# A weights phase moved into the attention phase that stands before it

### Which function is being tuned?

```python
def _weight_fake_quant(w):
    scale = jnp.max(jnp.abs(w), axis=1, keepdims=True) / QMAX
    return jnp.clip(_ste_round(w / scale), -QMAX - 1.0, QMAX) * scale
...
x = x + _L0_attn_ref(_layernorm(x), ...)             # attention phase, all 64 batches
x = x + _L0_xattn_ref(_layernorm(x), ctx_1024)       # attention phase
x = x + _L0_ffn_ref(_layernorm(x), clip_x, clip_down, w_gate, w_up, w_down)  # 704 x 256 weights
x = x + _L1_attn_ref(_layernorm(x), Wq, bq, Wk, bk, Wv, bv, Wp, bp)          # 256 x 256
x = x + _L1_xattn_ref(_layernorm(x), ctx_1024, ctx_1024, Wq, Wk, Wv, Wp, focusing_factor)
x = x + _L1_ffn_ref(_layernorm(x), w_freq_real, w_freq_imag, bias)  # fft, product, ifft: one 256 x 256 matrix
```

### What was edited?

The weights phase is gone as a phase of its own. Its loads are issued by SyncE in units 1 to 11 of the attention phase, its quantisation is cut into 13 pieces that VectorE takes one to a unit in units 5 to 17, and its constants are made by GpSimd in units 3 to 5. Its 26 jobs of TensorE (three products, then turns) with their copies by ScalarE are put among the steps of the last unit, in four banks that the unit's front (projections) has left. All numbers of `AT` are new, and so is `PERIOD`. The diff, cut to its core:

```diff
+    LOAD_FROM = 1
+    QUANTISE_FROM = 5
-    AT = {"load_x": 1849, "load_xT": 1850, "stats0": 803, "rstd0": 2545, "rrow": 2918, "xnT": 2006,
...
-    PERIOD = 2800
+    AT = {"load_x": 0, "load_xT": 90, "stats0": 1248, "rstd0": 1531, "rrow": 2480, "xnT": 2882, "xbo": 4100,
+           "kabp": 3950, "kab": 3992, "ab": 4279, "ss": 4211, "arow": 4481, "rk": 4347, "kn": 4491,
+           "qgp": 4132, "qg": 4440, "vp": 4573, "vT": 5112, "ktr": 4926, "kT": 4970, "G": 5065,
+           "D": 4572, "U": 5026, "B0p": 5283, "B0": 5185, "U_out": 4991, "blocks_in": 5344,
+           "invert": 5759, "inverse_out": 6878, "inverse_in": 6970, "Zp": [7911, 8402, 8698],
...
+           "load_w": 5, "kept": 4103, "quantise": 4192,
+           "jp": [5403, 5623, 5843, 6063, 6283, 6503, 6723, 6943, 7163, 7383, 7603, 7823, 8043, 8263, 8483, 8703, 8923, 9143, 9363, 9583, 9803, 10023, 10243, 10463, 10683, 10903],
+           "je": [5513, 5733, 5953, 6173, 6393, 6613, 6833, 7053, 7273, 7493, 7713, 7933, 8153, 8373, 8593, 8813, 9033, 9253, 9473, 9693, 9913, 10133, 10353, 10573, 10793, 11013]}
+    PERIOD = 2938
...
+            def load_weights(u):
+                n = u - LOAD_FROM
+                if n in (0, 1):
+                    dst, w = ((gate, A["L0_ffn_w_gate"]), (up, A["L0_ffn_w_up"]))[n]
...
+                if n in (3, 4, 5, 6, 7):
+                    for name in list(turned)[2 * (n - 3):2 * (n - 3) + 2]:
+                        sp.dma_start(square[name][:, :, :], turned[name].rearrange("(k p) d -> p k d", p=P)
+                                     ).then_inc(s_lw, 16)
...
+            def job_out(n):
+                def step(u):
+                    if u < UNITS - 1:
+                        return
+                    if n == 0:
+                        act.wait_ge(s_kc, 10)
+                    act.wait_ge(s_jp, n + 1)
+                    jobs[n][1](act, job_banks[n % JOB_BANKS]).then_inc(s_je, 1)
+                return step
...
+            def quantise(u):
+                which, stage = divmod(u - QUANTISE_FROM, 4)
...
+                if stage == 0:
+                    dve.wait_ge(s_lf[which], 16 * many)
+                    for m, j0, j1 in parts:
+                        dve.tensor_reduce(scale[0:m, j0:j1], w[0:m, j0:j1, :], axis=AX_X, op=ALU.max,
+                                          apply_absolute_value=True).then_inc(done, 1)
...
+            def job(n):
+                def step(u):
+                    if u < UNITS - 1:
+                        return
+                    if n == 0:
+                        pe.wait_ge(s_U, NT * B)
+                        pe.wait_ge(s_B0, B)
+                        pe.wait_ge(s_lw, 16 * OTHERS)
+                        for q, last in zip(s_qs, (12, 12, 6 + ND + 1)):
+                            pe.wait_ge(q, last)
+                    if n >= JOB_BANKS:
+                        pe.wait_ge(s_je, n - JOB_BANKS + 1)
+                    if n == 10:
+                        pe.wait_ge(s_je, 2)
+                    jobs[n][0](pe, job_banks[n % JOB_BANKS]).then_inc(s_jp, 1)
+                return step
...
-def phase_weights(nc, A, K):
...
-        phase_attention(nc, A, x2, xn3, K.ident, K.peak)
         keep_weights(sb, K)
-        clear_semaphores(nc, numbers)
-        phase_weights(nc, A, K)
+        phase_attention(nc, A, K, x2, xn3)
         clear_semaphores(nc, numbers)
```

More of the change, by code:

```diff
@@ L39, in rows, with phase_attention @@
     return dram[bass.ds(b, 1), :, :].rearrange("o (t p) d -> p (o t) d", p=P)
-def phase_attention(nc, A, x2, xn3, ident, peak):
+def phase_attention(nc, A, K, x2, xn3):
     CH = 2
@@ L54, in phase_attention @@
     PITCH = NB * (BLK * P + BLK)
+    ident, peak = K.ident, K.peak
+    LOAD_FROM = 1
+    QUANTISE_FROM = 5
     RX = 4
@@ L57, in phase_attention @@
     R3 = 3
-    AT = {"load_x": 1849, "load_xT": 1850, "stats0": 803, "rstd0": 2545, "rrow": 2918, "xnT": 2006,
[L60 to L63, removed]
[3 rows of a table removed]
-           "x1": 8772, "load_ctx": 9649, "cxm": 8444, "cxc": 10496, "ctr": 9094, "cT": 9175,
[3 rows of a table removed]
-    PERIOD = 2800
+    AT = {"load_x": 0, "load_xT": 90, "stats0": 1248, "rstd0": 1531, "rrow": 2480, "xnT": 2882, "xbo": 4100,
[3 rows of a table added]
+           "invert": 5759, "inverse_out": 6878, "inverse_in": 6970, "Zp": [7911, 8402, 8698],
[3 rows of a table added]
+           "load_ctx": 7321, "cxm": 8536, "cxc": 8574, "ctr": 9134, "cT": 9178, "tr": 9508,
[3 rows of a table added]
+           "load_w": 5, "kept": 4103, "quantise": 4192,
+           "jp": [5403, 5623, 5843, 6063, 6283, 6503, 6723, 6943, 7163, 7383, 7603, 7823, 8043, 8263, 8483, 8703, 8923, 9143, 9363, 9583, 9803, 10023, 10243, 10463, 10683, 10903],
+           "je": [5513, 5733, 5953, 6173, 6393, 6613, 6833, 7053, 7273, 7493, 7713, 7933, 8153, 8373, 8593, 8813, 9033, 9253, 9473, 9693, 9913, 10133, 10353, 10573, 10793, 11013]}
+    PERIOD = 2938
     with ExitStack() as ctx:
@@ L161, in phase_attention @@
         idle = sb("idle", [P, 1])
+        square = {n: sb(n, [P, ND, D]) for n in ("wq", "wk", "wv", "wp", "xq", "xk", "xv", "xp", "wr", "wi")}
+        dft = sb("dft", [P, 3, ND, D])
+        gate = sb("gate", [P, NI, D])
+        up = sb("up", [P, NI, D])
+        down = sb("down", [P, ND, I])
+        inv = sb("inv", [P, 2 * NI + ND])
+        t1 = sb("t1", [P, ND, D])
+        t2 = sb("t2", [P, ND, D])
         f0, f1, h, g_ = [[ctx.enter_context(nc.psum_tensor(f"a_{n}{p}", [P, 512], F32)) for p in range(CH)]
@@ L254, in phase_attention @@
         s_pk = sem("peak_part")
+        s_lf = sems(3, "ffn_loaded")
+        s_lw = sem("others_loaded")
+        s_kc = sem("kept_constants")
+        s_qs = [sem(f"quantising{n}") for n in range(3)]
+        s_jp = sem("job_product")
+        s_je = sem("job_out")
         WEIGHTS = 6 * ND + 8
@@ L264, in columns @@
             return ap.rearrange("p (b a c) -> p b a c", a=2, c=w)[:, :, odd, :]
+        tiles = [(j, min(P, I - j * P)) for j in range(NI)]
+        turned = {"wq": A["L1_attn_Wq"].rearrange("h e d -> (h e) d"), "wk": A["L1_attn_Wk"].rearrange("h e d -> (h e) d"),
+                  "wv": A["L1_attn_Wv"].rearrange("h e d -> (h e) d"), "wp": A["L1_attn_Wp"],
+                  "xq": A["L1_xattn_Wq"], "xk": A["L1_xattn_Wk"], "xv": A["L1_xattn_Wv"], "xp": A["L1_xattn_Wp"],
+                  "wr": A["L1_ffn_w_freq_real"], "wi": A["L1_ffn_w_freq_imag"]}
@@ new lines, in phase_attention @@
+        small = [(K.bp[:, 0, :], A["L1_attn_bp"]), (K.bf[:, 0, :], A["L1_ffn_bias"]),
+                 (K.bq[:, 0, :], A["L1_attn_bq"].rearrange("h e -> (h e)")),
+                 (K.bk[:, 0, :], A["L1_attn_bk"].rearrange("h e -> (h e)")),
+                 (K.bv[:, 0, :], A["L1_attn_bv"].rearrange("h e -> (h e)")),
+                 (K.clip[:, 0:1], A["L0_ffn_clip_x"]), (K.clip[:, 1:2], A["L0_ffn_clip_down"]),
+                 (K.focus[:, :], A["L1_xattn_focusing_factor"]), (K.rank[:, 0, :], A["rank"])]
@@ L266, in _ @@
+        OTHERS = len(turned) + 3 + len(small)
         @block.sync
         def _(sp):
+            def load_weights(u):
+                n = u - LOAD_FROM
+                if n in (0, 1):
+                    dst, w = ((gate, A["L0_ffn_w_gate"]), (up, A["L0_ffn_w_up"]))[n]
+                    sp.dma_start(dst[:, 0:NI - 1, :], w[0:(NI - 1) * P, :].rearrange("(k p) d -> p k d", p=P)
+                                 ).then_inc(s_lf[n], 16)
+                    sp.dma_start(dst[0:LASTI, NI - 1, :], w[(NI - 1) * P:I, :]).then_inc(s_lf[n], 16)
+                if n == 2:
+                    sp.dma_start(down[:, :, :], A["L0_ffn_w_down"].rearrange("(k p) d -> p k d", p=P)
+                                 ).then_inc(s_lf[n], 16)
+                if n in (3, 4, 5, 6, 7):
+                    for name in list(turned)[2 * (n - 3):2 * (n - 3) + 2]:
+                        sp.dma_start(square[name][:, :, :], turned[name].rearrange("(k p) d -> p k d", p=P)
+                                     ).then_inc(s_lw, 16)
+                if n in (8, 9, 10):
+                    c = n - 8
+                    sp.dma_start(dft[:, c, :, :], A["dft"][c, :, :].rearrange("(k p) d -> p k d", p=P)
+                                 ).then_inc(s_lw, 16)
+                    for dst, w in small[3 * c:3 * c + 3]:
+                        sp.dma_start(dst, w.partition_broadcast(P)).then_inc(s_lw, 16)
@@ L356, in _ @@
                       AT["load_xT"]: lambda u: load_xT(u) if u else None,
-                      AT["load_ctx"]: load_ctx,
+                      AT["load_ctx"]: load_ctx, AT["load_w"]: load_weights,
                       AT["U_out"]: U_out, AT["blocks_in"]: blocks_in, AT["inverse_out"]: inverse_out,
@@ L457, in scaled_maxima, with kept_constants @@
                                        ALU.mult).then_inc(s_nm, 1)
-            schedule({AT["rstd0"]: rsqrt(0), AT["rstd1"]: rsqrt(1), AT["rstd2"]: rsqrt(2),
+            def kept_constants(u):
+                if u == 3:
```

(236 more changed lines are left out.)

### Where does the old version spend its time?

The page is one execution under the profiler, slowest core; times in us unless marked ns, Lnnn a source line. Parts: engine busy times, 40 slices in busy tenths (PEclk is TensorE's granted clock), DMA queues, the critical chain, the costliest instruction groups (busy, mean ns, idle before and its releaser), DMA issues. The chain is left out here.

```text
span 1951.6 us, 31573 instructions; the slowest of 8 cores (1924.3 to 1951.6 us)
## 1 busy us (share of the span) xinstructions
PE 1615.0 (83%) x10072; PEld 1222.7 (63%) x10072; DVE 1294.2 (66%) x3593; ACT 962.4 (49%) x2447; POOL 677.5 (35%) x1576
## 2 busy tenths in 40 slices
PE   4799999999999999999963578884487888866747
PEld 4688888888888888888853234442355655534536
DVE  2467767767676667676653389997566666536684
ACT  2356556555555565555531478884133444434231
POOL 2565655655656556556420111111211111100101
PEclk9899999999999999999976799998689999976666
DMA  3243332332333333323215362221100110001000
GB/s 87 73 117 93 105 98 76 102 89 80 96 85 92 97 78 100 97 77 97 60 37 131 97 173 76 69 62 43 36 8 13 48 49 6 6 13 33 22 22 22
DMA packets 223316, 135.01 MB, mean 69 GB/s; under 512 B 77320, under 2 KB 221872, under 8 KB 223152
## 3 DMA queue, kind: packets, MB, share of 16 engines
q1 hardware_dynamic: 223152, 133.00, 24.7%
HBM read 92.58 MB, written 40.37 MB: 68 GB/s over the span
## 5 line engine op out<-in xcount | busy, mean ns | idle before, releaser
L828 PE MATMUL a_f<-a_xT,a_Wqgv 128*128 128x256 f32 x768 | 178.6, 382 | 0.5 <-ACT a_gT L501 0.4
L828 PEld LDWEIGHTS a_f<-a_xT,a_Wqgv 128*128 128x128 f32 x768 | 140.7, 190 | 23.5 <-issue 6.4
L1386 DVE SCALAR_TENSOR_TENSOR b_h<-b_u,b_su,b_si 128x512 f32<-128x512 f32 x192 | 134.0, 732 | 23.2 <-ACT b_si L1343 22.2
L1343 ACT ACTIVATE b_si<-b_g,b_sg 128x512 f32<-128x512 f32 x192 | 127.4, 683 | 42.1 <-PE b_g L1420 36.2
L1420 PE MATMUL b_g<-b_xT,k_wg 128*128 128x512 bf16 (+1 forms) x384 | 118.2, 390 | 31.5 <-ACT b_xT L1325 16.5
L611 DVE BATCH_NORM_STATS2 a_stats<-a_x 128x6 f32<-128x256 f32 x384 | 134.2, 411 | 11.5 <-POOL a_idle L390 6.7
L402 POOL TENSOR_TENSOR a_rstd<-a_mv,a_lneps 128x4 f32<-128x4 f32 x96 | 19.3, 201 | 323.5 <-DVE a_mv L619 307.6
L437 POOL TENSOR_TENSOR a_Xb<-a_Xb,a_outer 32x14 f32<-32x14 f32 (+6 forms) x448 | 114.0, 255 | 35.1
L433 POOL TENSOR_TENSOR a_outer<-a_Xb,a_Gb 32x14 f32<-32x14 f32 (+6 forms) x448 | 112.2, 250 | 35.3
L1420 PE MATMUL b_u<-b_xT,k_wu 128*128 128x512 bf16 (+1 forms) x384 | 116.4, 385 | 0.0
L1375 DVE TENSOR_REDUCE b_parts<-b_h 128x1 f32<-128x1024 f32 x96 | 114.9, 1198 | 0.0
(11 more groups left out here) (369 smaller groups left out, 4292.9 us busy)
## 6 DMA issues: line engine op xcount, KB each, us to landing
a_x<-in_x SPq DMA_DIRECT2D x64, 256.0 KB, 4.4
a_xT<-in_xT SPq DMA_DIRECT2D x64, 256.0 KB
xn_scratch<-a_xno SPq DMA_DIRECT2D x64, 256.0 KB, 2.3
b_x<-xn_scratch SPq DMA_DIRECT2D x32, 512.0 KB, 3.7
a_U_rows<-a_U SPq DMA_DIRECT2D x64, 128.0 KB, 1.8
a_N<-a_N_rows SPq DMA_DIRECT2D x32, 256.0 KB, 2.9
a_M<-a_M_rows SPq DMA_DIRECT2D x32, 256.0 KB, 3.4
h_scratch<-b_h SPq DMA_DIRECT2D x8, 768.0 KB, 6.5
```

The lines of the kernel that those rows point to most:

```text
L828: last = pe.matmul(bank[:, at:at + T], Wqgv[:, m, k, :], xT[s][:, k, :], start=k == 0, stop=k == ND - 1)
L1343: act.activation(si[n % BANKS][0:m, :], gate[n % BANKS][0:m, :], ACT.Silu, scale=sg[0:m, j:j + 1]).then_inc(s_si, 1)
L1386: dve.scalar_tensor_tensor(h[i % 2][0:m, j, :], up[t % BANKS][0:m, :], su[0:m, j:j + 1], si[t % BANKS][0:m, :], ALU.mult, ALU.mult).then_i ...
```

### How long did it take before?

| what | value |
|---|---|
| time, median of 3 runs (lowest to highest) | 1947.83 us (1947.36 to 1948.14) |
| the profiled execution | 1953.4 us; span of its slowest core 1951.6 us |
| spans of the 8 cores | 1924.3 to 1951.6 us |
| TensorE busy (matmuls) | 1615.0 us, 83% |
| VectorE, ScalarE, GpSimd busy | 1294.2, 962.4, 677.5 us |
| one unit of the attention phase | 84.9 us for three (first half product at 903.53, then at 988.43) |
| weights phase | from 1024.40 to 1078.81 us after the span's start |

### What was predicted before the run?

TensorE was taken to set the pace in the attention units, and engines waiting for one another to fill the weights phase. Sum: 1947.8 - 54.4 + 10 + 2 = 1905.4; predicted 1906 us, range 1895 to 1919.

### Did it help?

Faster: a run takes 2.3% less time than it did.

| what | before | after |
|---|---|---|
| time, median of 5 runs | 1948.14 us (from 1947.36) | 1908.08 us (from 1901.87) |
| undisturbed runs against each other | 1 | 0.9769 (95%: 0.9742 to 0.9797) |
| the profiled execution | 1953.4 us, slowest core 1951.6 | 1908.08 us, slowest core 1906.4 |
| spans of the 8 cores | 1924.3 to 1951.6 us | 1889.1 to 1906.4 us |
| next phase's first load, slowest core | 1078.81 us | 1042.11 us |

In two of the five runs after the change one die ran at a lower granted clock; the ratio leaves them out, and with it the time is about 1903 us: 45 us less.

The account below looks back on a forecast made before the run.

Parts of the forecast that it names:

- Loads, then quantisation, then products and turns: In the weights phase the engines wait for one another in this order; removing the phase takes away 54.4 us.
- about 42 us would go: Whole kernel: 54.4 us of weights phase removed, 10 us back for TensorE's work and 2 us for quantisation.
- The unit itself keeps its period: Attention units: all schedule numbers differ, but each engine's own steps keep their order, so the period should stay.
- The 2 us allowed for the quantisation: Attention units: quantisation spread over 13 units, about 1 us of VectorE in each; 2 us allowed in all.
- the 13.20 us that the prediction read from one stretch: Weights phase: VectorE's busy time in its stretch, most of it taken to be quantisation.
- the 28 of the prediction: Attention units: a unit taken as 28 us, of which VectorE idles about 8 us.
- About 10 us of the jobs are left on the path: Last attention unit: of TensorE's 19 to 20 us of products and turns, about 10 us still lengthen the path.
- 6 us of filled gaps and 3 us won by the clock: Last attention unit: some 6 us fill TensorE's gaps; some 3 us won because TensorE, no longer idling, keeps its clock.
- 19 to 20: Last attention unit: TensorE's time in us for the moved products and turns at full clock, from 21.0 us before.

### Why was the prediction right, and where its terms were off?

**The main cause.** What went away is a phase of its own between two busy ones, 54.4 us on the profiled core, in which TensorE first waited for loads and then did its products and turns with nothing beside them. From the last but one attention unit's first half product to the next phase's first load, the final stretch, the median core took 115.0 us before and 71.1 after, 43.9 us less, and the whole kernel became 45 us faster (0.9769 of before). Putting the parts back behind the units one at a time gives this:

| kernel | final stretch, median | more than the row above |
|---|---|---|
| the change | 71.1 us | |
| jobs of TensorE behind its last step | 73.6 us | 2.6 us (from unrounded times) |
| and the quantisation behind VectorE's last step | 100.4 us | 26.8 us |
| the kernel before: the loads too, in a phase of their own | 115.0 us | 14.6 us |

Read from below, hiding the loads alone is worth 14.6 us, because the quantisation then holds TensorE in their place. Hiding the quantisation as well is worth 26.8, most of it its own 17.5 us, for which all jobs wait in these kernels, and the 8 us by which the jobs can then run beside VectorE's last steps. Where exactly the jobs stand in the last unit is worth least. These are prices in this order only. That the quantisation has the largest price does not make it what held up the kernel before.

**"Loads, then quantisation, then products and turns": one link too many.** The prediction saw these three follow one another in the phase that went away. In the kernel before, the quantisation lay beside the loads, as its last two pieces show (start, duration, engine, line, tiles, then the wait and what ended it):

```profile
1052.73 0.35 DVE L1135 COPY k_srep<-k_sdown 128x128 f32<-128x128 f32 x2
...
1055.69 0.29 DVE L1137 TENSOR_SCALAR k_bq<-k_bq 128x256 f32<-128x256 f32 x1 [2.61 <-DMA k_rank<-in_rank]
```

TensorE's first product, too, began only with the last load, 31.3 us after the first was issued, and on all eight cores that was 0.9 to 8.6 us after the quantisation of the weights had ended. The chain was loads, then products and turns (21.0 us). The slip cost the forecast nothing, as it took away the whole phase. But hiding the quantisation alone would by this trace have saved next to nothing; no run tried it.

**The prediction that about 42 us would go: right.** It took 54.4 away, gave 10 back for TensorE's jobs in the last unit and 2 for the quantisation, and came to 1906 us; about 1903 was measured.

**"The unit itself keeps its period": right.** The new schedule numbers alone, without the fold, kept the kernel at 1.0006 of its time. With the fold, a core that does not come late is as busy in its steady units as before, when TensorE had 197.56 of 200 us; the busy time by stretch on core 3 of the kernel after (PE, PEld, DVE, ACT, POOL, clock, DMA share, GB/s):

```profile
200.00:400.00 200.00, 197.62 (x1286) 167.55 (x1286) 149.39 (x474) 114.66 (x383) 115.87 (x286) 1.00 0.39 100
```

VectorE has 8 us more in that stretch, TensorE loses nothing. From the first half product of unit 5 to that of unit 17, in which VectorE takes all but the first of the 13 pieces, six of the eight cores took 358.7 to 359.8 us, and all eight took 358.6 to 359.0 before; the last two are the late cores below. The 2 us allowed for the quantisation were too much for the six, though it is longer than the 13.20 us that the prediction read from one stretch: 16.1 us before, from 1037.00 to 1053.08. A steady unit takes 29.9 us; the 28 of the prediction had the shorter last one, 25.0 us, in its mean.

**"About 10 us of the jobs are left on the path": right in size.** On the profiled cores the way from the last but one unit's first half product to the last unit's grew from 988.44 - 963.40 = 25.0 to 1006.24 - 970.22 = 36.0 us, 11.0 more (10.8 in the median of the eight cores); from there to VectorE's last step of the phase it stayed the same, 34.1 before and 34.0 after. Twelve jobs stand ahead of the last half product, three products and nine turns. The other fourteen small jobs, standing among the steps that wait for one another, cost nothing that shows.

**"6 us of filled gaps and 3 us won by the clock": both are there, with other sizes.** The way from the last but one unit's first half product to VectorE's last step of the phase, in TensorE's time (medians of eight cores, counted from the timelines; the ends of matmuls are modelled, so the split is an estimate):

| | before | after | jobs cut to their first instruction |
|---|---|---|---|
| the whole way | 58.6 us | 69.2 us | 63.6 us |
| busy with the jobs alone | 0 | 17.5 us | 3.5 us |
| busy with the units' own work | 45.6 us | 41.7 us | 46.2 us |
| idle | 13.0 us | 10.0 us | 13.7 us |

So the jobs took 17.5 us and not 19 to 20, filled 3.0 us of gaps and not 6, and TensorE's own work became 3.9 us shorter and not 3: 17.5 - 3.0 - 3.9 = 10.6 us on the path. The errors cancelled, which is luck. What made the same work shorter is the clock: the granted clock between 980 and 1020 us rose from 0.83 and 0.78 to 1.00, the full one of the two levels, 2.4 GHz, and it was the jobs that held it. With the jobs cut to their first instruction it fell to 0.67 in ten microseconds around the last unit's half product, a mean of the full level and of the lower one, 1.2 GHz; that kernel's final stretch was only 5.6 us shorter, though 14 us of jobs were gone. The Trainium skill, page "TensorE: Matmul & The Clock Gate", part 1, says that the throttled clock is the default and that activity releases it; the trace agrees, with 0.55 before in the stretch from 1010 to 1020 us, where TensorE was busy 4.47 of 10, and 1.00 where the jobs filled it.

These 7 us are not what the placing is worth against the simplest other order. Put behind the last step, the jobs run alone for 22 us, partly at the low clock (their first four matmuls took 1.92 us, and 1.10 in the changed kernel), and the final stretch is only 2.6 us longer, because 8 us of that pass beside VectorE's last steps. The prediction did not weigh that order.

**What the prediction left out: cores that come late.** Two of the eight cores in the profile after reached the last but one unit at 970 and 975 us, the others at 959 to 964, and those two set the time. Before, all came at 960 to 965. Moving the loads and the quantisation into the middle units still left one core at 969 us, with the time at 1901 us, so the cause is open. The trace shows only where the two lost the time: they came to their first unit's first half product at 68.0 and 68.8 us, the others at 60.7 to 64.4, and from unit 5 to unit 10 they took 152.5 and 156.3 us, the others 149.5 to 150.4; the granted clock there was 1.00 on the one and 0.98 on the other. In that execution the lateness is worth up to 10 us: the six other cores' spans end by 1896.6 us, these two at 1905.6 and 1906.4.

**What the two profiles must not be read for.** The slowest cores' spans differ by 45.2 us, of which 36.7 lie before the next phase's first load (43.5 in the final stretch, less 6.8 by which that core came later). The remaining 8.5 us lie behind, in a last phase of 196.6 us before and 187.1 after. That is not the change's work: in the profile of before the last phase ran at a mean granted clock of 0.67 on that core and the other three of its die, at 0.75 on the other die, where it took 185.0 us; and with the new numbers alone it took 183.5 to 187.0 us on every core while the kernel kept its old time.

### What carries over to other kernels?

A preparing phase between two busy ones costs the chain of its waits, not the sum of its work. Look for what releases each engine there: in this one it was the last load, and the quantisation beside it cost nothing that shows. Hiding one link hands the wait to the next: with the loads alone hidden, 14.6 of 43.9 us were won, and the quantisation then held TensorE. An engine with some 9 us idle in each 30 us unit took about 17 us of such work in pieces, and on six of the eight cores the engine that sets the pace lost no more than about 1 us by it. For the last link a clever place was worth little: work behind the last step already overlaps with whatever the other engines still have to finish.

### What was not expected of the hardware?

Leaving TensorE less to do made the work that remained slower: with the 26 jobs cut to their first instruction, the granted clock fell to 0.67 in ten microseconds around the last unit's half product, where the changed kernel kept 1.00, and TensorE's own work up to VectorE's last step took 46.2 us in place of 41.7. With 3.7 us more of waits, 14 us of omitted jobs shortened the way by 5.6 us only. How much of these waits comes from the copies that were left in was not measured apart. Filling an engine's idle time near a dependent chain can pay for a part of itself: here 17.5 us of jobs made the way 10.6 us longer.
